# Attention and mixture of experts on one core: a second attention tile turned on VectorE, regrouped with the first by one train of sixteen transfers, in a new order of work

## The chip, the cores and the metric

One core of one Trainium2 chip runs the whole program. The metric is the time of one execution in microseconds (us) on the device, the median of several runs.

## The reference

The input `x` has 2 batches of 1024 rows of 128 numbers, all in 32-bit floats. The reference adds an attention block and then a mixture of experts to it:

```python
h = layernorm(x)                                   # over the 128 columns
q, k, v = split(h @ qkv_w.T)                       # 16 heads of 64
q, k = rope(q), rope(k)                            # u * cos + rotate_half(u) * sin
p = softmax(where(causal, q @ k.T / 8, -inf))      # for each batch and head, 1024 x 1024
x = x + (p @ v) @ out_w.T
x = x + moe(layernorm(x))                          # top 2 of 8 experts, each with a capacity
```

An expert to which more rows are sent than its capacity (320) drops all of them. The kernel counts the rows of each expert first and skips the experts' products where none of the 8 keeps its rows, which is so for this input. Nearly all the time goes into the attention.

## The kernel before

**Steps.** Two heads (a pair) of one batch make a step: 8 pairs times 2 batches, 16 steps. The 1024 queries of a step are two groups c = 0, 1 of four tiles j = 0 to 3 of 128 queries; causality leaves tile (c, j) with 4c + j + 1 blocks of 128 keys, so tile (1, 3) is the longest with 8 blocks and (1, 2) the second with 7.

**Operations.** The orders below name operations by a letter and digits; h is the head of the pair.

- `J` x: projections of queries and keys on TensorE (L959 to L967), copied out of PSUM by ScalarE (L606). `W` hf: the swap of halves for the rope, two transfers on SP's queue (L430). GpSimd multiplies and adds (L527, L537) and makes `qk_r`.
- `V` hf: projection of values (L974), copied by ScalarE (L614).
- `S` c j: scores of a tile for both heads on TensorE into `s_ps` (L992). `S` c j h on VectorE: adds the mask, takes the row maxima and moves the scores into `p_head` (L775); on ScalarE: the exponential with row sums (L625). There is one set of score banks: a tile with c = 1 takes both halves of it, so TensorE waits for the maxima of the tile before.
- `T` c j x: a part of the probabilities is turned by TensorE, up to four 128x128 blocks at a time against the identity, into a bank of PSUM (L1005), and copied into `pt` by VectorE (L783) or ScalarE (L632), whichever order names it.
- `Q` 1 j h on VectorE: the other way to turn a tile. VectorE transposes 32x32 blocks inside the SBUF (L788, `flip`) into `by_block`, and sixteen transfers on SP's queue (`X`, L432 to L439, `regroup`) move the blocks between the four groups of 32 partitions into `regrouped`. Before, only tile (1, 3) goes this way (`BLOCK_TURNED = (3,)`, L36).
- `P` c k: values product over the `pt` tiles (L1037). `Q` 1 j on TensorE: the same over `regrouped`, 128 columns at a time (L1019). Both add into `o_ps`; ScalarE copies it (`P` on ScalarE, L637), TensorE multiplies with `out_wT` (`Y`, L1053) and VectorE adds to `y` (`Y` c h, L803).
- `A` kind on SP: loads of the next pair's weights, 0 for `w_qk`, 1 for `w_v`, 2 for `w_out` (L441 to L455), in every second step.

**Order.** Each engine walks its own order string (L53 to L70). One pass of the four strings is a frame here. A name without a sign belongs to the step of the frame, `+` to the step after it, `-` to the step before it, so the frames overlap three steps. `run` (L364) emits a frame -1 with the `+` items alone, frames 0 to 15, and a frame 16 with the `-` items alone; `placed` hangs the work of the start (`XT`, `XC`, `XR`, `XL`, `XD`: the first layer norm) and of the end (`GN`, `GT`, `GC`, `GL`: the second one and the gate) on named items. An engine never leaves its order: where it has to wait, all that is behind it waits too. Semaphores count the items of each kind; `ranks` works out the counts from the strings.

**Ring.** `T`, `J`, `V` and `Y` share three banks of PSUM, `ring_ps` (L108 to L117). Each use takes the next bank in TensorE's order and waits until the use before it in that bank has been copied or added (`bank_free`, L945).

**The end.** When the last `Y` of a batch is added, VectorE takes the statistics of the second layer norm (L690, three portions: eight, four and four tiles of rows), GpSimd and VectorE normalize, TensorE turns the rows and computes the gate's logits, and VectorE and GpSimd choose the two experts and count. The second portion is four tiles of the last step.

Of the kernel before, what the change touches and what calls it, by code (L numbers as in the profile page):

```python
# [39 lines left out]

def items(text):
# [1141 lines left out]
```

## Time and profile before

| | |
|---|---|
| median of 3 runs | 557.77 us (557.76 to 561.44) |
| profiled execution | 558.51 us |
| its span, from the first to the last instruction | 556.6 us |
| mean granted TensorE clock | 0.98 |
| TensorE matmul busy | 513.7 us (92%) |
| VectorE busy | 421.2 us (76%) |
| ScalarE busy | 330.4 us (59%) |
| GpSimd busy | 252.3 us (45%) |

Busy time is the union of an engine's instructions. Matmuls overlap in the trace, so the mean length of one is longer than what it adds to the chain. "SPq" in the rows is SP's queue, where a transfer's row shows how long its issue took. L12 is line 12 of the kernel.

### The profile page before, as it was taken

The page shows a single profiled execution, that of the slowest core. Times are in us where ns is not written, and L with a number is a line of the kernel's source. Part 1 is how long each engine was busy: PE and PEld are TensorE (multiplying, and loading weights), DVE is VectorE, ACT ScalarE, POOL GpSimd, SP SyncE. Part 2 cuts the span into 40 slices and gives each one's busy share as a digit, 9 for nine tenths or more (in the row PEclk, how much of TensorE's full clock was granted, in tenths as well). Part 3 has the DMA queues.
Part 4 walks back from the last instruction along what each step waited for, and adds up shares of the span by engine and source line. Part 5 has one row for each costly group of instructions (what it writes and reads, how often), then busy time and mean ns, then how long its engine had stood idle before and what let it go on. Part 6 is the DMA issues. An engine that isn't in the chain of part 4 may idle for free.

```text
span 556.6 us, 12501 instructions
## 1 busy us (share of the span) xinstructions
PE 513.7 (92%) x3906; PEld 349.2 (63%) x3906; DVE 421.2 (76%) x1383; ACT 330.4 (59%) x752; POOL 252.3 (45%) x149
## 2 busy tenths in 40 slices
PE   1576999999999999999999999999999999999772
PEld 1344775767666666757676666667576766665652
DVE  5866677777787877778777878777787778787667
ACT  1256575857565666757575656667575766665320
POOL 2706436190907354371809172553619091730345
PEclk9998899999999999999999999999999999999995
DMA  5103222141304132231404031322304040312020
GB/s 182 76 1 119 47 89 64 39 125 48 105 11 132 39 104 47 89 72 47 113 30 120 20 123 28 108 58 84 71 38 123 30 120 10 115 44 58 19 73 3
DMA packets 25927, 39.27 MB, mean 71 GB/s; under 512 B 5936, under 2 KB 13360, under 8 KB 25904
## 3 DMA queue, kind: packets, MB, share of 16 engines
q1 hardware_dynamic: 25040, 37.77, 23.5%
q10 hardware_dynamic: 864, 1.22, 0.6%
q8 instruction: 12, 0.20, 0.2%
q14 instruction: 11, 0.09, 0.0%
HBM read 4.36 MB, written 1.05 MB: 10 GB/s over the span
## 4 chain that ended last, share of the span: by engine, by line
PE 85%; POOL 5%; DVE 5%; ACT 2%; issue 2%; DMA 1%; SPq 0%; POOLq 0%; DVEq 0%; ACTq 0%
PE s_ps L992 25%; PE ring_ps L1005 18%; PE o_ps L1037 17%; PE ring_ps L974 6%; PE o_ps L1019 5%; PE ring_ps L1053 5%; PE ring_ps L965 3%; PE ring_ps L967 2%; PE ring_ps L966 2%; DVE stats L690 1%; DVE y L803 1%; POOL r L504 1%; DMA y<-in_x 1%; ACT p_head L625 1%; POOL p_head L521 0%
## 5 line engine op out<-in xcount | busy, mean ns | idle before, releaser
L625 ACT ACTIVATE p_head<-p_head,neg_max 128x128 f32<-128x128 f32 (+7 forms) x256 | 195.1, 766 | 78.8 <-DVE neg_max L775 78.8
L775 DVE CUSTOM_DVE_ANT_0 p_head<-s_ps,mask 128x256 f32<-128x256 f32 (+7 forms) x256 | 184.7, 754 | 41.0 <-issue 40.9
L527 POOL TENSOR_TENSOR qk<-qk,cos_s 128x1024 f32<-128x1024 f32 x30 | 71.1, 2371 | 240.7 <-DMA qk_swap<-qk 240.7
L992 PE MATMUL s_ps<-qk_r 64*128 64x512 f32 (+3 forms) x768 | 151.7, 514 | 8.3 <-POOL qk_r L537 4.1
L1005 PE MATMUL ring_ps<-ident,p_head 128*128 128x128 f32 x896 | 120.3, 278 | 2.4 <-DVE pt L783 1.9
L1005 PEld LDWEIGHTS ring_ps<-ident,p_head 128*128 128x128 f32 x896 | 100.6, 142 | 18.8 <-issue 5.1
L783 DVE COPY pt<-ring_ps 128x512 f32<-128x512 f32 (+2 forms) x160 | 89.5, 593 | 26.0 <-PE ring_ps L1005 25.8
L992 PEld LDWEIGHTS s_ps<-qk_r 64*128 64x128 f32 x768 | 64.5, 189 | 64.0 <-issue 58.0
L1037 PE MATMUL o_ps<-pt,v 128*64 128x384 f32 (+3 forms) x704 | 103.5, 442 | 0.0
L1037 PEld LDWEIGHTS o_ps<-pt,v 128*64 128x64 f32 x704 | 47.7, 137 | 52.4 <-issue 44.0
L803 DVE SCALAR_TENSOR_TENSOR y<-ring_ps,inv_sum,y 128x128 f32<-128x128 f32 x256 | 72.0, 345 | 7.3 <-PE ring_ps L1053 4.8
L632 ACT ACTIVATE pt<-ring_ps 128x512 f32<-128x512 f32 (+1 forms) x96 | 51.7, 580 | 37.3 <-PE ring_ps L1005 37.2
L537 POOL TENSOR_TENSOR qk_r<-qk,qk_swap 128x1024 f32<-128x1024 f32 x30 | 70.9, 2365 | 2.5
L527 POOL TENSOR_TENSOR qk_swap<-qk_swap,sin_s 128x1024 f32<-128x1024 f32 x30 | 70.9, 2363 | 0.0
L614 ACT ACTIVATE v<-ring_ps 128x512 f32<-128x512 f32 x32 | 19.1, 598 | 53.9 <-PE ring_ps L974 53.9
L774 DVE MEMSET scored<- 128x1 f32 x256 | 15.1, 59 | 46.8 <-PE s_ps L992 46.7
L625 ACT ACTIVATION_READ_ACCUMULATOR p_head<-p_head,neg_max 128x1 f32 x256 | 48.7, 190 | 0.0
L606 ACT ACTIVATE qk<-ring_ps 128x512 f32<-128x512 f32 x64 | 38.3, 598 | 14.3 <-PE ring_ps L967 8.7
L974 PEld LDWEIGHTS ring_ps<-w_v,xnT 128*128 128x128 f32 x256 | 32.6, 200 | 17.4 <-issue 17.4
L788 DVE STREAM_TRANSPOSE by_block<-p_head 128x1024 f32<-128x1024 f32 x32 | 39.6, 1238 | 1.1 <-ACT p_head L625 1.1
L1053 PEld LDWEIGHTS ring_ps<-w_out,o_t 64*128 64x128 f32 x512 | 33.6, 188 | 8.6 <-DVE pt L783 0.8
L974 PE MATMUL ring_ps<-w_v,xnT 128*128 128x128 f32 x256 | 38.7, 297 | 0.0
(92 smaller groups left out, 374.2 us busy)
## 6 DMA issues: line engine op xcount, KB each, us to landing
qk_swap<-qk SPq DMA_DIRECT2D x64, 256.0 KB, 2.4
regrouped<-by_block SPq DMA_DIRECT2D x256, 64.0 KB, 2.0
y<-in_x SPq DMA_DIRECT2D x4, 256.0 KB, 7.7
w_qk<-in_qkv_wT SPq DMA_DIRECT2D x8, 128.0 KB, 2.1
out_y<-y SPq DMA_DIRECT2D x1, 1024.0 KB, 5.1
cos_s<-in_cos ACTq DMA_DIRECT2D x1, 512.0 KB, 5.3
sin_s<-in_sin ACTq DMA_DIRECT2D x1, 512.0 KB, 6.4
w_v<-in_qkv_wT SPq DMA_DIRECT2D x8, 64.0 KB, 1.8
```

The costliest lines, as they stand in the source:

```text
L527: pool.tensor_tensor(dst[:, hf, :, :], dst[:, hf, :, :], rotary(tab, hf), ALU.mult).then_inc(rope_part, 1)
L537: pool.tensor_tensor(qk_r[:, b % 2, hf, :, :], qk[:, hf, :, :], qk_swap[:, hf, :, :], ALU.add).then_inc(rope_ready, 1)
L625: nc.scalar.activation(rows, rows, ACT.Exp, scale=-1.0, bias=neg_max[:, n:n + 1], accum_out=row_sum[:, b % 2, c, h, j:j + 1]).then_inc(pro ...
L632: nc.scalar.activation(out_rows, in_rows, ACT.Copy).then_inc(pt_act[c], 1)
L775: nc.vector.tensor_tensor_reduce(probs[c][h][:, p_off(c, j):p_off(c, j) + w], s_bank(c, j, h)[:, 0:w], mask[:, 8 * P - w:8 * P], -1.0, 3.4 ...
L783: nc.vector.tensor_copy(out_rows, in_rows).then_inc(pt_dve[c], 1)
L803: ins = nc.vector.scalar_tensor_tensor(out=rows, in0=bank(PE_ITEM["Y", c] + (h,))[:, j * P:(j + 1) * P], scalar=inv_sum[:, c, h, j:j + 1], ...
L974: mm = nc.tensor.matmul(bank(PE_ITEM["V", hf])[:, t * P:(t + 1) * P], xnT[:, col:col + P], w_v[:, :], start=True, stop=True)
L992: mm = nc.tensor.matmul(s_bank(c, j, h)[:, 512 * hf:512 * hf + width], qk_r[rows, b % 2, c, 0, j * P:(j + 1) * P], qk_r[rows, b % 2, hf, 1 ...
L1005: mm = nc.tensor.transpose(bank(item)[:, n * P:(n + 1) * P], probs[c][h][:, o:o + P], ident[:, :])
L1037: mm = nc.tensor.matmul(o_ps[64 * h:64 * h + 64, first_col:cols], v[:, b % 2, ki, 64 * h:64 * h + 64], pt[c][:, h, ki, first_col:cols], st ...
L1053: mm = nc.tensor.matmul(bank(item + (h,))[:, j * P:(j + 1) * P], o_t[rows, c, j * P:(j + 1) * P], w_out[rows, :], start=True, stop=True)
```

## The change

Tile (1, 2) goes the way of tile (1, 3): its four parts on TensorE (T120 to T123) and their copies go, VectorE transposes it (Q120, Q121), and both tiles lie side by side in one `by_block` and one `regrouped`, so that the sixteen transfers move both: 32 rows of 960 numbers (7 + 8 blocks, two heads, 32 queries) in place of 32 rows of 512. `pt1` and the values product over it shrink to tiles (1, 0) and (1, 1), and TensorE gets a product Q12 beside Q13. All four order strings are new. SP now also increments two semaphores that nobody waits for, ahead of a train and of a load.

```diff
-BLOCK_TURNED = (3,)
-WIDE = 4 - len(BLOCK_TURNED)
-CHUNKS = {0: [(0, 2), (2, 4)], 1: [(0, 2), (2, 4), (4, 4 + WIDE)]}
+TRAINS = ((2, 3),)
+TRAIN = {j: n for n, train in enumerate(TRAINS) for j in train}
+WIDE = 4 - len(TRAIN)
+CHUNKS = {0: [(0, 2), (2, 4)], 1: [(0, 2), (2, 4), (4, 4 + WIDE)] if WIDE else []}
...
 SP_ORDER = items("""
-    W0+ W1+ A0 X30 X31 X32 X33 A1 A2
+    W0+ W1+ A0 X00 X01 A1- X02 X03 A2
 """)
...
-PE_EXTRA = {"first": placed("S01+: XT2 XT3", "V0+: XD0"), "over": placed("P14-: GT0 GT1", "Y1-: GL0 GT2 GL1")}
-ACT_EXTRA = {"first": placed("S100: XC2 XC3"), "over": placed("P1-: GC0 GC1 GC2")}
-DVE_EXTRA = {"first": placed("S000+: XR1", "S001+: XL2 XL3"), "last": placed("Y11-: GN0", "Y00: GN1")}
+PE_EXTRA = {"first": placed("S02+: XT2 XT3", "Q12: XD0"), "over": placed("P14-: GT0 GT1", "Y1-: GL0 GT2 GL1")}
+ACT_EXTRA = {"first": placed("S011+: XC2 XC3"), "over": placed("P1-: GC0 GC1 GC2")}
+DVE_EXTRA = {"first": placed("S031+: XR1", "S011+: XL2 XL3"), "last": placed("Y11-: GN0"), "over": placed("Y00-: GN1")}
...
-        pt = [sb("pt0", [P, 2, 4, 512]), sb("pt1", [P, 2, 4 + WIDE, WIDE * P])]
-        by_block = {j: sb(f"by_block{j}", [P, 4, 2, 5 + j, 32]) for j in BLOCK_TURNED}
-        regrouped = {j: sb(f"regrouped{j}", [P, 4, 2, 5 + j, 32]) for j in BLOCK_TURNED}
+        pt = [sb("pt0", [P, 2, 4, 512])] + [sb("pt1", [P, 2, 4 + WIDE, WIDE * P])] * (WIDE > 0)
+        lengths = [sum(2 * (5 + j) for j in train) for train in TRAINS]
+        by_block = [sb(f"by_block{n}", [P, 4, length, 32]) for n, length in enumerate(lengths)]
+        regrouped = [sb(f"regrouped{n}", [P, 4, length, 32]) for n, length in enumerate(lengths)]
...
-            def regroup(p, b, j, keys):
+            def regroup(p, b, n, keys):
 
                 if keys == 0:
-                    await_step(sp, pv_done[1], PV_EACH[1], p, b - 1, PV_RANK[1, "Q", j])
-                    sp.wait_ge(blocks_turned[j], at(2, p, b, 2))
+                    await_step(sp, pv_done[1], PV_EACH[1], p, b - 1, max(PV_RANK[1, "Q", j] for j in TRAINS[n]))
+                    sp.sem_inc(regroup_free, 1)
+                    sp.wait_ge(blocks_turned[n], at(2 * len(TRAINS[n]), p, b, 2 * len(TRAINS[n])))
                 for queries in range(4):
-                    sp.dma_start(regrouped[j][32 * keys:32 * keys + 32, queries, :, :, :],
-                                 by_block[j][32 * queries:32 * queries + 32, keys, :, :, :]).then_inc(blocks_moved[j], 16)
+                    sp.dma_start(regrouped[n][32 * keys:32 * keys + 32, queries, :, :],
+                                 by_block[n][32 * queries:32 * queries + 32, keys, :, :]).then_inc(blocks_moved[n], 16)
...
                 elif kind == 1 and not (isinstance(nxt, int) and nxt == PAIRS):
                     sp.wait_ge(v_done, at(2, p, b, 4))
+                    sp.sem_inc(weights_free, 1)
...
             def flip(p, b, j, h):
-                await_step(dve, blocks_moved[j], 256, p, b - 1, 256)
+                await_step(dve, blocks_moved[TRAIN[j]], 256, p, b - 1, 256)
                 dve.wait_ge(probs_ready[1], at(8, p, b, EXP_RANK[1, j, h]))
-                nc.vector.transpose(by_block[j][:, :, h, :, :].rearrange("p i k q -> p k i q"),
-                                    probs[1][h][:, p_off(1, j):p_off(1, j + 1)]).then_inc(blocks_turned[j], 1)
+                nc.vector.transpose(by_block[TRAIN[j]][:, :, blocks(j, h), :].rearrange("p i k q -> p k i q"),
+                                    probs[1][h][:, p_off(1, j):p_off(1, j + 1)]).then_inc(blocks_turned[TRAIN[j]], 1)
```

The new order strings in full, as the prediction goes through them:

```
TensorE  S12 T110- J1+ T100- J0+ T112- T031 T102- S10 T021 T111- J3+ J2+ T030 T010 S11 P10- P12- P14- V0
         V1 T020 T101 T000 S03+ S02+ Y0- S01+ P00 P02 S00+ Y1- S13+ Q13 Q12
VectorE  S030+ S031+ S020+ S011+ S021+ Y01- S010+ S001+ S000+ Y10- S130+ S131+ Y00- Y11- S121+ S120+
         Q130+ T112 T102 T031+ S101+ T021+ S100+ Q120+ Q131+ Q121+ S111+ T030+ T010+ S110+ T020+
```

In the changed kernel the code lies some lines lower, 13 from L455 on: L992 is L1005, L1005 is L1018, L1019 is L1032, L1037 is L1050.

TensorE at the end of a frame, before: the scores S13 (512 x4), V1, the transpositions T112, T110, T102 (10 blocks), Q13 over `regrouped`, and the scores S11.

```order
L992 MATMUL s_ps<-qk_r 128x512 x4
L974 MATMUL ring_ps<-w_v,xnT 128x128 x4
L1005 MATMUL ring_ps<-ident,p_head 128x128 x10
L362 REGISTER_ALU
L1016 REGISTER_ALU
L1019 MATMUL o_ps<-regrouped,v 64x128 x16
L992 MATMUL s_ps<-qk_r 128x512 x2
L992 MATMUL s_ps<-qk_r 128x256 x2
```

The same place now: the scores S00, the output Y1, the scores S13 and both products over `regrouped`; the frame ends there.

```order
L1005 MATMUL s_ps<-qk_r 128x128 x2
L1066 MATMUL ring_ps<-w_out,o_t 128x128 x8
L366 REGISTER_ALU
L1000 REGISTER_ALU
L1005 MATMUL s_ps<-qk_r 128x512 x4
L1029 REGISTER_ALU
L1032 MATMUL o_ps<-regrouped,v 64x128 x30
L382 REGISTER_ALU
L382 COMPARE_AND_BRANCH
```

The product over `regrouped` has 30 matmuls in place of 16, and no transposition stands between S13 and it.

VectorE in the middle of a frame, before, from the second maximum of S13 (1024 wide) over three copies to the first of the two transposes of tile (1, 3).

```order
L775 ISA p_head,neg_max<-s_ps,mask 128x1024
L775 ISA neg_max 128x1
L781 REGISTER_ALU
L783 COPY pt<-ring_ps 128x2x2x128
L781 REGISTER_ALU
L783 COPY pt<-ring_ps 128x2x128
L781 REGISTER_ALU
L783 COPY pt<-ring_ps 128x4x128
L362 ISA
L787 REGISTER_ALU
L788 STREAM_TRANSPOSE by_block<-p_head 128x8x4x32
```

And now, from the copy T021 over the second maximum of S10 (640 wide) to the last three of four transposes, of tiles (1, 2), (1, 3) and (1, 2).

```order
L796 COPY pt<-ring_ps 128x3x128
L787 MEMSET scored 128x1
L788 ISA p_head,neg_max<-s_ps,mask 128x640
L788 ISA neg_max 128x1
L800 REGISTER_ALU
L801 STREAM_TRANSPOSE by_block<-p_head 128x7x4x32
L800 REGISTER_ALU
L801 STREAM_TRANSPOSE by_block<-p_head 128x8x4x32
L800 REGISTER_ALU
L801 STREAM_TRANSPOSE by_block<-p_head 128x7x4x32
```

The copies have moved ahead of the transposes, and three transposes in a row release the train.

SP's queue in the second frame of a pair, before (two swaps of two transfers, the train, the branch of the loop) and now.

```order
L428 REGISTER_ALU
L430 DMA qk_swap<-qk 64x1024 x2
L428 REGISTER_ALU
L430 DMA qk_swap<-qk 64x1024 x2
L362 REGISTER_ALU
L438 DMA regrouped<-by_block 32x512 x16
L378 REGISTER_ALU
```

```order
L437 REGISTER_ALU
L439 DMA qk_swap<-qk 64x1024 x2
L437 REGISTER_ALU
L439 DMA qk_swap<-qk 64x1024 x2
L366 REGISTER_ALU
L448 DMA regrouped<-by_block 32x960 x8
L462 ISA
L464 ISA
L464 DMA w_v<-in_qkv_wT 128x128
L448 DMA regrouped<-by_block 32x960 x8
L382 REGISTER_ALU
```

The load of `w_v`, which waits for both V projections of the frame, has moved into the middle of the train.

## Rows read from the trace of the kernel before

**Rows 1.** Busy time of each engine in one frame (view by windows).

```profile
core 0: us, PE busy (x) PEld busy (x) DVE busy (x) ACT busy (x) POOL busy (x), PEclk, DMA share, GB/s
225.02:255.70 30.68, 30.68 (x242) 20.88 (x242) 23.83 (x78) 20.14 (x46) 15.36 (x8) 1.00 0.26 77
```

**Rows 2.** Chain that ended last, start and end: start us, us, what.

```profile
30.97 0.69 DVE xnT_lo L763
...
44.39 2.36 DMA qk_swap<-qk
...
71.45 1.46 PE ring_ps L1005 x12
...
501.24 2.39 PE ring_ps L1005 x18
```

**Rows 3.** The same chain inside one frame.

```profile
225.02 1.46 PE ring_ps L1005 x12
226.48 0.38 PE ring_ps L965
...
229.37 1.28 PE s_ps L992 x8
...
233.37 1.70 PE s_ps L992 x8
...
235.97 4.03 PE o_ps L1037 x28
...
245.88 2.30 PE o_ps L1037 x16
248.18 1.92 PE s_ps L992 x8
...
251.19 1.13 PE ring_ps L1005 x10
252.31 1.90 PE o_ps L1019 x32
```

**Rows 4.** Timeline of VectorE in that frame: start us, us, engine, line, operation.

```profile
235.27 1.09 DVE L775 CUSTOM_DVE_ANT_0 p_head<-s_ps,mask 128x896 f32<-128x896 f32 x1
236.28 0.09 DVE L775 DVE_READ_ACCUMULATOR2_ANT neg_max<- 128x1 f32 x1
...
252.59 1.62 DVE L783 COPY pt<-ring_ps 128x512 f32<-128x512 f32 x3
254.12 1.24 DVE L788 STREAM_TRANSPOSE by_block<-p_head 128x1024 f32<-128x1024 f32 x1
```

**Rows 5.** Timeline of VectorE in frame 0.

```profile
44.08 1.24 DVE L788 STREAM_TRANSPOSE by_block<-p_head 128x1024 f32<-128x1024 f32 x1
45.24 0.52 DVE L783 COPY pt<-ring_ps 128x384 f32<-128x384 f32 x1
```

**Rows 6.** Groups of instructions by form: count, busy us, mean ns, idle before.

```profile
L527 POOL TENSOR_TENSOR qk<-qk,cos_s 128x1024 f32<-128x1024 f32 x30 | 71.1, 2371 | 240.7 <-DMA qk_swap<-qk 240.7
...
L775 DVE CUSTOM_DVE_ANT_0 p_head<-s_ps,mask 128x640 f32<-128x640 f32 x32 | 25.2, 821 | 0.0
```

**Rows 7.** Timeline of SP's queue.

```profile
235.10 10.09 SPq L438 DMA_DIRECT2D regrouped<-by_block  x16
251.38 0.34 SPq L452 DMA_DIRECT2D w_v<-in_qkv_wT  x1
```

**Rows 8.** The page's DMA issues: count, KB each, median us to landing.

```profile
qk_swap<-qk SPq DMA_DIRECT2D x64, 256.0 KB, 2.4
regrouped<-by_block SPq DMA_DIRECT2D x256, 64.0 KB, 2.0
```

**Rows 9.** Windows inside a train and inside a swap (columns as in rows 1).

```profile
205.25:205.90 0.65, 0.65 (x6) 0.31 (x6) 0.61 (x4) 0.00 (x0) 0.57 (x2) 1.00 0.46 104
...
230.20:230.80 0.60, 0.60 (x8) 0.41 (x5) 0.00 (x0) 0.55 (x2) 0.00 (x0) 1.00 1.00 396
```

**Rows 10.** Timeline of TensorE in frame 0.

```profile
54.06 1.65 PE L992 MATMUL s_ps<-qk_r 64*128 64x128 f32 x8 [4.06 <-POOL qk_r L537]
```

**Rows 11.** Timeline of VectorE in the last frames.

```profile
532.07 0.88 DVE L690 BATCH_NORM_STATS2 stats<-y 128x6 f32<-128x128 f32 x4
```

More of the change, by code:

```diff
@@ L53 @@
 PE_ORDER = items("""
-    T122- T111- T120- J1+ J0+ J2+ T021 T121- S10 T000 T020 T100- J3+ T010 T030 S12 Y0- P10- P12-
-    P14- S00+ S01+ V0+ T101 T123 T031 S03+ S02+ Y1- P00 P02 S13+ V1+ T112 T110 T102 Q13 S11+
+    S12 T110- J1+ T100- J0+ T112- T031 T102- S10 T021 T111- J3+ J2+ T030 T010 S11 P10- P12- P14- V0
+    V1 T020 T101 T000 S03+ S02+ Y0- S01+ P00 P02 S00+ Y1- S13+ Q13 Q12
 """)
 DVE_ORDER = items("""
-    S010+ S011+ S000+ T101 S001+ T123 T031 S030+ S020+ S021+ S031+ Y10- Y11- S130+ S131+ T112 T102
-    T110 Q130+ S111+ S110+ Q131+ T021+ T121 T000+ S101+ S100+ T010+ S120+ Y01 S121+ Y00
+    S030+ S031+ S020+ S011+ S021+ Y01- S010+ S001+ S000+ Y10- S130+ S131+ Y00- Y11- S121+ S120+
+    Q130+ T112 T102 T031+ S101+ T021+ S100+ Q120+ Q131+ Q121+ S111+ T030+ T010+ S110+ T020+
 """)
 ACT_ORDER = items("""
-    T122- T111- T120- J1+ J0+ J2+ S010 S110 T020 T100- J3+ T030 S031 S101 S121 S100 V0+ P1- S120
-    S000+ S021+ S111 S020+ S001+ P0 V1+ S030+ S130+ S131+ S011+
+    S010 S021 T110- J1+ T100- J0+ S121 S120 T111- S001 J3+ J2+ S101 P1- S020 V0 V1 T000 T101 S100 P0
+    S110 S030+ S111 S011+ S130+ S131+ S000+ S031+
 """)
 SP_ORDER = items("""
-    W0+ W1+ A0 X30 X31 X32 X33 A1 A2
+    W0+ W1+ A0 X00 X01 A1- X02 X03 A2
 """)
@@ L88 @@
 FLIP_RANK = {}
-for _j in BLOCK_TURNED:
-    _own = sorted((-i[1], n, i[4]) for n, i in enumerate(DVE_ORDER) if i[0] == "Q" and i[3] == _j)
-    FLIP_RANK.update({(_j, h): n + 1 for n, (_, _, h) in enumerate(_own)})
+for _train in TRAINS:
+    _own = sorted((-i[1], n, i[3:]) for n, i in enumerate(DVE_ORDER) if i[0] == "Q" and i[3] in _train)
+    FLIP_RANK.update({key: n + 1 for n, (_, _, key) in enumerate(_own)})
 EXP_RANK = ranks(ACT_ORDER, "S")
@@ L272, in attention_moe_kernel @@
         pt_ready = [sem(f"pt_ready{c}") for c in range(2)]
-        blocks_turned = {j: sem(f"blocks_turned{j}") for j in BLOCK_TURNED}
-        blocks_moved = {j: sem(f"blocks_moved{j}") for j in BLOCK_TURNED}
+        weights_free = sem("weights_free")
+        regroup_free = sem("regroup_free")
+        blocks_turned = [sem(f"blocks_turned{n}") for n in range(len(TRAINS))]
+        blocks_moved = [sem(f"blocks_moved{n}") for n in range(len(TRAINS))]
         pt_dve = [sem(f"pt_dve{c}") for c in range(2)]
@@ L396, in chunks_under, with blocks @@
             return [n for n, (lo, hi) in enumerate(CHUNKS[c]) if lo < k1 and k0 < hi]
+        def blocks(j, h):
+            first = sum(2 * (5 + i) for i in TRAINS[TRAIN[j]] if i < j) + h * (5 + j)
+            return slice(first, first + 5 + j)
         def last_reader(c, j, x):
@@ L1020, in block_values @@
                                               v[:, b % 2, ki, 64 * h:64 * h + 64],
[L1021 removed]
+                                              regrouped[TRAIN[j]][:, :, blocks(j, h).start + ki, :], start=(ki == 0), stop=(ki == 4 + j),
                                               skip_group_check=True)
```

9 lines of the change are left out of this document (5 added, 4 removed).

## The prediction

> **What bounds the kernel now.** I first read the steady state: busy time of each engine over one frame, from one pass of the order strings to the next. [rows 1] TensorE is busy 30.68 of 30.68 us, VectorE 23.83 and ScalarE 20.14. Then the chain that ended last: frame 1 starts with its twelve transpositions at 71.45 and frame 15 at 501.24 [rows 2], so 14 full frames of (501.24 - 71.45)/14 = 30.70 us. Inside a frame the chain is TensorE alone, piece behind piece [rows 3]. So a TensorE instruction taken out shortens the frame by its own length, as long as no other engine becomes later than TensorE; and one added lengthens it. What lies before frame 1 (71.5 us) and behind the start of frame 15 (556.6 - 501.2 = 55.4) has to be read by itself.
>
> **TensorE's sum for one frame.** Removed: 14 of 56 transpositions (T120 to T123: 4+3+4+3). The first and last of the six pieces of a frame have 12 in 1.46 us and 10 in 1.13 [rows 3], 0.118 each: -1.65 us. The values product over turned tiles (P10 to P14) shrinks from 28 instructions of up to 384 columns to 24 of up to 256 (each printed matmul runs as two instructions): 9216 columns to 5632. It cost 4.03 us, 0.437 ns a column, and its narrower relative P0 2.30 us for 5120 columns, 0.449 ns [rows 3]; I take the dearer price: 2.53 us, -1.50. Added: Q12 with 28 instructions of 128 columns. Q13 is 32 of the same kind in 1.90 us [rows 3], 0.059 each: +1.66. In all -1.49, a frame of 29.21 us. The columns multiplied are the same, so the gain is the transpositions less 0.16 for narrower pieces.
>
> **VectorE and the ring.** VectorE loses three copies (10 to 7) and gains two transposes. Three copies take 252.59 to 254.12, 1.53 [rows 4]; a 1024-wide transpose holds the engine from 44.08 to 45.24, 1.16 [rows 5]; for 896 columns I take 1.03. Net +0.5, some 24.4 of 29.2: it has room on average, so the question is single deadlines. The tightest stretch is the one behind S12. S12 starts at 233.37 and takes 1.70 [rows 3]; its first maximum starts at 235.27, 0.20 later, and one maximum holds VectorE 1.01 (235.27 to 236.28) [rows 4]. In the new order VectorE then has both maxima, Q130, and copies T112, T102, T031 in a row: 0.20 + 2.02 + 1.16 + 1.53 = 4.91 us after S12's end (+0.08 until it is written). TensorE wants the ring bank of T031 back for T111, and gets there after T110, J1, T100, J0, T112, T031, T102, S10 and T021: 25 transpositions of 0.118 less the four of T111 itself, that is 21 or 2.47, two projections of 0.73 (226.48 to 229.37 holds three and six transpositions) and S10's 1.28 [rows 3]: 5.21. Margin 0.2 us. J2 wants T021's bank: 0.20 + 0.74 (a 640-wide maximum of 0.82 less the same overlap [rows 6]) + 0.52 (T021's copy [rows 5]) = 1.46 after S10, against 0.35 + 0.47 + 0.73 = 1.55. Margin 0.1. S13 against the last maximum of S00 comes to about 0.1 too. I allow 0.1 us a frame for such places: 29.3.
>
> **The train.** SP's sixteen transfers stand for 10.09 us, 0.63 each [rows 7], and one lands 2.0 us behind its issue [rows 8]. They grow from 32 rows of 2048 bytes to 32 of 3840. What holds the pace now is issuing: the DMA engines are busy 0.46 of the time at 104 GB/s, while the swap runs them at 1.00 and 396 GB/s with rows of 4096 [rows 9]. A row of 2048 takes an engine about 0.46 x 0.63/2 = 0.145 us, one of 4096 about 0.165; two rows of 3840 take 0.33, at worst (by bytes) 0.54, less than 0.63. So I take 0.63 again. Ends: 0.34, the issue of w_v [rows 7], and 0.63 x 1.875 = 1.18, all by bytes. Swap's fourfold size lands only 0.4 later [rows 8]; I keep 2.0.
> When does it start? VectorE goes on without a break after T031: S101 0.74, T021 0.44, S100 0.74, Q120 1.03, Q131 1.16, Q121 1.03, that is 10.05 after S12's end, 11.85 into the frame; 0.1 to SP, with the increment. SP's queue has the two swaps ahead (J2 is projected by 9 us) and, in every second frame, A1 in the middle: the w_v load that waits for V1 (some 16 us into the frame; the eighth transfer is issued at 17) and costs 0.35 [rows 7]. Behind A1 stand the last eight transfers and w_out. The new semaphore increments on SP show nowhere in the trace: between nothing and the 0.34 of a whole issue; I take less than 0.1, since that is about all that lies between two issues of the train, and there are two at most a frame. So the train lands at 11.95 + 10.1 + 2.0 = 24.05, with A1 24.4. TensorE reaches Q13 at 29.21 - 1.90 - 1.66 = 25.65. Hidden, with 1.2 to 1.6 us to spare; that margin is what covers it.
> The rows of 32 partitions put one more limit in sight. The Trainium skill (SBUF — State Buffer, "Door 1: The DMA port swizzle") says that 32 adjacent partitions reach only half of the DMA ports and gives 189 GB/s measured for them. By it, as an estimate, 1.97 MB need 10.4 us where issuing needs 10.1: 0.3 us of the margin, and 0.3 us once at the end. The trace has the train at 104 GB/s, under that limit, so no run yet shows it; its 396 GB/s are of a transfer over both halves.
>
> **Start and end.** Before, TensorE waited 4.06 us for the rope on GpSimd until 54.06 [rows 10], which answers to a swap that landed from 44.39 on [rows 2]. Now S03, S02, S01, S00, S13 and S12 come first. The last xnT_lo is ready at 31.66 in the trace [rows 2]; its copies on ScalarE now stand behind an exp and a maximum, 2.2 by my estimate: 33.9; the maxima of S02's second head, S01 and S00 1.7, S13 2.0, its maxima 2.5, S12 1.7 and two projections 1.5 end J0 about 43.4, and the same chain (copy, two swaps, 2.4 to land, three products of 2.37 [rows 6], 11.4 in all) lets S03 start near 54.8. The second half of the rope is 7.1 later, 61.9; then S13 1.92 [rows 3], Q13 and Q12 3.56: frame 1 at 67.4, with some loss from waits 68. That is -3.5 against 71.45 (bounds -6 and +1).
> The last frame has no next step to fill it. The train again lands 24 us in, but TensorE, without four projections (2.9) and five tiles of scores (4.5), reaches Q13 between 18 and 21: it waits. Q13 and Q12 end at 27.6; 18 transpositions and their last copies 30.7; values 33.2; the gate's first transpositions, behind GpSimd's normalization, 35.2; both outputs 37.0; VectorE's additions then bring the second-last statistics to 39.5. Before they started 532.07 - 501.24 = 30.8 into it [rows 11]. +8.7 (bounds +4 and +11).
>
> **The sum.** Against the profiled execution, 558.51 us (span 556.6 and 1.9 around it): -14 x (30.70 - 29.3) = -19.6, -3.5, +8.7: 544.1. That execution lies 0.74 above the median of 557.77, so 543.4; I say 543.
>
> **Rivals.**
> (a) VectorE stalls TensorE. If the three tight places cost 0.8 us or more a frame, frames are 30.1 and the time 558.51 - 8.4 + 5.2 - 0.7 = 554.6: no change. For it: margins of 0.1 to 0.2 rest on durations added up. Against: the wait at one place gives slack at the next.
> (b) The train becomes the bound: slower. The loop is S12 to Q121 11.95, train, Q13 and Q12 3.56, next S12. At 12.1 (12.5 with A1) it is 27.6 to 28.0 and hidden; from 13.7 on it sets the frame, and from 14.8 the kernel is no faster than before, since 14 frames must earn the 5.2 of start and end. If pace goes with bytes, 18.9 + 2.0 = 20.9, the frame is 36.4 and the time 557.8 + 14 x 5.7 + 5.2 + 8.8 for the last wait = 652. Against: engines less than half busy [rows 9], 0.4 us more for a fourfold swap [rows 8].
> (c) The change takes nothing off TensorE, because narrow products run at their weight loads. Then frames stay 30.7 and the ends make it 563. Against: Q13 has the narrowest products, at 0.059 us [rows 3].
> (d) Start and end cost nothing net: 538. It lies inside the range.
>
> **How the numbers follow.** The forecast with (d) has 0.79, times of 533 to 552. (a) has 0.11, 552 to 563; (c) 0.02, half of it on either side of 563; (b) has 0.08. A measurement of this kernel tells about 1% from no change, so faster is below 552.2 and slower above 563.3. The range for 8 in 10: down to 533 (frames of 29.2, start -6, end +4 give 535, less 2 for the tight places being priced too dear), up to 557, which takes in most of (a).
>
> **What would show it.** Right: frames of 29.2 to 29.5 in the chain, TensorE without idle time in them, 0.63 us an issue in the train, the last train landing before Q13 by over 1 us in full frames, frame 1 near 68, a TensorE wait before the last Q13 of 3 to 6 us. Wrong: TensorE waiting for a copy or maximum of VectorE (a), or for the regrouped tile in every frame (b), frames near 30.7 without waits (c).

## The result and the profile after

The changed kernel takes 551.59 us (median of four, 551.05 to 552.21) where the kernel before took 557.96 beside it: a ratio of 0.9872, 95% interval 0.9832 to 0.9912. It is 1.3% faster: the direction and the range held, but of the 14.8 us predicted 6.4 came. The profiled span went from 556.6 to 549.7 us, 6.9 us less, and splits as the prediction did: in front of frame 1, 14 full frames, and what lies behind the start of frame 15.

First the full frames. Busy time of each engine in one of them, and in the part of another that holds a train (view by windows, columns as in [rows 1]):

```profile
218.56:247.76 29.20, 29.14 (x252) 20.33 (x251) 24.16 (x78) 19.13 (x46) 15.38 (x8) 1.00 0.43 110
231.00:241.00 10.00, 9.94 (x85) 6.72 (x83) 6.65 (x27) 3.96 (x9) 9.84 (x6) 1.00 0.86 189
```

A frame is 29.20 us and 99.8% of it is TensorE; VectorE has 24.16 of it, where some 24.4 were summed. During the train the DMA engines are busy 0.86 of the time at 189 GB/s, where [rows 9] had 0.46 and 104. The chain inside that frame answers to [rows 3]:

```profile
218.63 1.71 PE s_ps L1005 x8
...
222.76 1.13 PE ring_ps L1018 x10
...
226.79 0.43 PE ring_ps L978
...
230.04 2.53 PE o_ps L1050 x24
...
235.31 0.06 issue
...
244.41 3.43 PE o_ps L1032 x60
```

It is TensorE piece behind piece again. The narrower values product takes 2.53 us, as predicted, and Q13 with Q12 3.43 (3.56 predicted). Two small things are to be seen: the first product of the projection J2 takes 0.43 where the others take 0.23, and there is a gap of 0.06 among the transpositions. Both are read here as waits for a ring bank; an experiment below (turns_back) prices them. SP's queue in the same frame, and the page's line on the train (answering [rows 7] and [rows 8]):

```profile
230.58 10.11 SPq L448 DMA_DIRECT2D regrouped<-by_block  x16
```

```profile
regrouped<-by_block SPq DMA_DIRECT2D x256, 120.0 KB, 2.3
```

The train starts 11.95 us into the frame (11.95 predicted), keeps its pace of 0.63 us an issue with rows nearly twice as long, and a transfer lands 2.3 us after its issue began. The last one so lands 230.58 + 15 x 0.634 + 2.3 = 242.4, and TensorE wants it at 244.41: 2.0 us to spare. In the next frame the load of `w_v` lies in the middle of the train; there the last transfer lands near 272.2 and Q13 starts at 273.61, which leaves 1.4.

Now the chain at the start and at the end of the span (answering [rows 2] and [rows 10]):

```profile
35.09 0.69 DVE xnT_lo L776
...
44.10 2.51 PE s_ps L1005 x8
...
50.29 2.38 DMA qk_swap<-qk
...
67.08 1.99 PE s_ps L1005 x8
...
72.49 1.71 PE s_ps L1005 x8
...
481.66 1.70 PE s_ps L1005 x8
...
516.89 1.06 PE s_ps L933 x8
517.96 1.09 PE ring_ps L1066 x16
519.05 1.37 issue
520.42 1.18 PE ring_ps L1066 x16
...
523.91 0.89 DVE stats L703 x4
...
530.26 1.10 PE s_ps L933 x4
...
532.04 1.89 PE s_ps L939 x8
533.95 0.20 DVE g_max L729
```

Frame 1 starts at 72.49 in place of 71.45 (1.0 later; 3.5 earlier was predicted). Frames follow at (481.66 - 72.49)/14 = 29.23. Behind the start of frame 15 lie 549.7 - 481.66 = 68.0 us in place of 55.4: 12.6 more, 8.7 predicted. 1.0 - 20.6 + 12.6 = -7.0, the difference of the spans but for rounding. TensorE's own timeline of the opening shows where its part went (columns as in [rows 10]):

```profile
30.70 1.23 PE L1005 MATMUL s_ps<-qk_r 64*128 64x256 f32 x4
36.32 0.80 PE L1005 MATMUL s_ps<-qk_r 64*128 64x128 f32 x4 [4.40 <-DVE neg_max L788]
37.74 3.78 PE L1005 MATMUL s_ps<-qk_r 64*128 64x512 f32 x8 [0.62 <-DVE neg_max L788]
44.10 2.51 PE L1005 MATMUL s_ps<-qk_r 64*128 64x512 f32 x8 [2.58 <-DVE neg_max L788]
46.54 0.80 PE L978 MATMUL ring_ps<-xnT_hi,w_hi 128*128 128x512 f32 x1
47.14 0.63 PE L979 MATMUL ring_ps<-xnT_lo,w_hi 128*128 128x512 f32 x1
```

Between idle stretches of 4.40, 0.62 and 2.58 us, S13 takes 3.78 us, where the same piece takes 1.99 at 67.08; S12 takes 2.51 in place of 1.70, and a product of a projection 0.43 (start to start) in place of 0.23. This is TensorE at half its pace. (The windows here print a granted clock of 1.00 up to 44 us, so the pace is read from durations; the last section comes back to this.)

The kernel before also began at half its pace, but had left it when its S13 came. Its timeline of TensorE in the same stretch:

```profile
29.41 1.92 PE L974 MATMUL ring_ps<-w_v,xnT 128*128 128x128 f32 x8
31.72 2.06 PE L992 MATMUL s_ps<-qk_r 64*128 64x512 f32 x8 [0.39 <-DVE xnT_lo L763]
35.56 1.99 PE L992 MATMUL s_ps<-qk_r 64*128 64x512 f32 x8 [1.78 <-DVE neg_max L775]
```

Its V0 takes 1.92 here, and V1, from 37.48 on, 1.16; S13, at 35.56, takes 1.99. It worked from 27.65 to 33.8 with one pause of 0.39. In the new order V0 and V1 have lost their `+` and so are gone from the opening, and TensorE stands still from 31.9 to 36.3.

### The profile page after: what moved, and what is told of

Its sections match the earlier page's. It is cut to its first block, busy times and chain, and to the rows that moved or that the text cites. A ratio compares the mean times of both kernels' runs of the same rounds, so it can differ in the third digit from the quotient of the medians.

```text
span 549.7 us, 12621 instructions
## 1 busy us (share of the span) xinstructions
PE 492.5 (90%) x4066; PEld 341.6 (62%) x4066; DVE 426.4 (78%) x1367; ACT 315.6 (57%) x736; POOL 253.4 (46%) x149
## 4 chain that ended last, share of the span: by engine, by line
PE 82%; POOL 6%; DVE 6%; issue 4%; ACT 1%; DMA 1%; SPq 0%; POOLq 0%; DVEq 0%; ACTq 0%
PE s_ps L1005 25%; PE ring_ps L1018 14%; PE o_ps L1050 13%; PE o_ps L1032 9%; PE ring_ps L1066 5%; PE ring_ps L987 5%; PE ring_ps L978 3%; PE ring_ps L980 3%; PE ring_ps L979 3%; DVE y L816 1%; POOL qk_r L550 1%; POOL qk L540 1%; POOL qk_swap L540 1%; PE s_ps L933 1%; DVE qk_r L856 1%
## 5 line engine op out<-in xcount | busy, mean ns | idle before, releaser
L638 ACT ACTIVATE p_head<-p_head,neg_max 128x512 f32<-128x512 f32 (+7 forms) x256 | 195.3, 765 | 31.1 <-DVE neg_max L788 31.1
L788 DVE CUSTOM_DVE_ANT_0 p_head<-s_ps,mask 128x512 f32<-128x512 f32 (+7 forms) x256 | 186.6, 754 | 31.6 <-issue 31.5
L1005 PE MATMUL s_ps<-qk_r 64*128 64x512 f32 (+3 forms) x768 | 158.7, 525 | 10.4 <-DVE neg_max L788 8.5
L1005 PEld LDWEIGHTS s_ps<-qk_r 64*128 64x128 f32 x768 | 66.8, 190 | 67.6 <-issue 57.2
L1018 PE MATMUL ring_ps<-ident,p_head 128*128 128x128 f32 x672 | 95.0, 278 | 2.4 <-ACT pt L645 1.2
L1018 PEld LDWEIGHTS ring_ps<-ident,p_head 128*128 128x128 f32 x672 | 75.5, 141 | 24.0 <-issue 11.8
L1050 PE MATMUL o_ps<-pt,v 128*64 128x256 f32 (+3 forms) x640 | 79.5, 395 | 0.7 <-ACT pt L645 0.7
L796 DVE COPY pt<-ring_ps 128x512 f32<-128x512 f32 (+2 forms) x112 | 63.7, 602 | 21.2 <-PE ring_ps L1018 21.1
L801 DVE STREAM_TRANSPOSE by_block<-p_head 128x1024 f32<-128x1024 f32 x64 | 71.5, 1155 | 0.0
L1050 PEld LDWEIGHTS o_ps<-pt,v 128*64 128x64 f32 x640 | 43.1, 136 | 39.8 <-issue 24.8
L1032 PEld LDWEIGHTS o_ps<-regrouped,v 128*64 128x64 f32 x960 | 52.1, 137 | 13.2 <-issue 12.4
L1032 PE MATMUL o_ps<-regrouped,v 128*64 128x128 f32 x960 | 55.9, 274 | 1.6 <-DMA regrouped<-by_block 1.6
L619 ACT ACTIVATE qk<-ring_ps 128x512 f32<-128x512 f32 x64 | 38.1, 596 | 10.1 <-PE ring_ps L980 8.3
L787 DVE MEMSET scored<- 128x1 f32 x256 | 15.1, 59 | 31.9 <-PE s_ps L1005 31.3
L1066 PE MATMUL ring_ps<-w_out,o_t 64*128 64x128 f32 x512 | 34.7, 274 | 2.4 <-issue 2.4
```

Of the source, the lines that this page charges most:

```text
L638: nc.scalar.activation(rows, rows, ACT.Exp, scale=-1.0, bias=neg_max[:, n:n + 1], accum_out=row_sum[:, b % 2, c, h, j:j + 1]).then_inc(pro ...
L788: nc.vector.tensor_tensor_reduce(probs[c][h][:, p_off(c, j):p_off(c, j) + w], s_bank(c, j, h)[:, 0:w], mask[:, 8 * P - w:8 * P], -1.0, 3.4 ...
L796: nc.vector.tensor_copy(out_rows, in_rows).then_inc(pt_dve[c], 1)
L801: nc.vector.transpose(by_block[TRAIN[j]][:, :, blocks(j, h), :].rearrange("p i k q -> p k i q"), probs[1][h][:, p_off(1, j):p_off(1, j + 1 ...
L1005: mm = nc.tensor.matmul(s_bank(c, j, h)[:, 512 * hf:512 * hf + width], qk_r[rows, b % 2, c, 0, j * P:(j + 1) * P], qk_r[rows, b % 2, hf, 1 ...
L1018: mm = nc.tensor.transpose(bank(item)[:, n * P:(n + 1) * P], probs[c][h][:, o:o + P], ident[:, :])
```

## The experiments

All are timed against the kernel before on their own chip; the ratio is to that. Frame 1 and the last part are read from each trace: the start of frame 1, and the time from the start of frame 15 (by TensorE's timeline) to the end of the span. These three columns come from one profile a kernel: four kernels with the same opening (the changed kernel, end_gate, end_output, end_busy) have frame 1 from 72.25 to 73.37, and four with the same end (the changed kernel and the three of the opening) have 68.1 to 70.0 behind frame 15. The kernel before had medians from 557.96 to 559.48 beside them, so differences of medians are good to some 1.5 us.

| kernel | median us | ratio, 95% interval | frame 1 at | frame | behind frame 15 |
|---|---|---|---|---|---|
| changed kernel | 551.59 | 0.9872 (0.9832 to 0.9912) | 72.42 | 29.20 | 68.1 |
| start_copies | 548.18 | 0.9799 (0.9765 to 0.9833) | 69.41 | 29.20 | 70.0 |
| start_busy | 546.63 | 0.9773 (0.9740 to 0.9806) | 67.30 | 29.21 | 68.2 |
| start_project | 547.38 | 0.9788 (0.9750 to 0.9825) | 66.43 | 29.21 | 69.4 |
| end_gate | 547.37 | 0.9787 (0.9755 to 0.9820) | 72.25 | 29.21 | 64.9 |
| end_output | 541.51 | 0.9677 (0.9644 to 0.9710) | 73.37 | 29.20 | 59.2 |
| end_busy | 551.10 | 0.9846 (0.9819 to 0.9873) | 73.17 | 29.21 | 66.9 |
| turns_back | 567.49 | 1.0154 (1.0115 to 1.0194) | 73.14 | 30.23 | 68.9 |
| train_twenty | 564.60 | 1.0093 (1.0059 to 1.0127) | 73.62 | 29.5 and 30.1, the first three 30.5 to 30.7 | 69.8 |
| both_ends | 537.39 | 0.9603 (0.9571 to 0.9635) | 67.01 | 29.21 | 59.6 |
| both_busy | 535.88 | 0.9586 (0.9562 to 0.9610) | 64.93 | 29.21 | 59.5 |

**The opening.** Three kernels ask what made frame 1 late: the place of the copies, TensorE's pace, or the way over swap and rope.

start_copies:

```
-ACT_EXTRA = {"first": placed("S011+: XC2 XC3"), ...
-DVE_EXTRA = {"first": placed("S031+: XR1", "S011+: XL2 XL3"), ...
+ACT_EXTRA = {"first": placed("S030+: XC2 XC3"), ...
+DVE_EXTRA = {"first": placed("S031+: XR1", "S020+: XL2 XL3"), ...
```

> Edit: in the opening alone ScalarE's four copies of the last two normalized groups stand behind the exp of the longest short row (S030) in place of the exp of S011, and VectorE's two xnT_lo in front of the maximum of S011. Theory A (the copies' place): in the trace the first copy waits until 32.95 though the transpositions end at 29.9 and 30.8; with the new place the last xnT_lo is written near 32.6 in place of 35.78, the block S00 starts near 33.8 (was 36.32), S13 near 35.2 (was 37.74), and as everything up to the swap follows from there, frame 1 starts near 70.0 in place of 72.49 and the time is 549. If frames or the end change too, that is not foreseen. Theory B (the pace of TensorE in the opening decides: S13 takes 3.78 us there and 1.99 in the steady state): S13 still takes over 3 us and frame 1 comes at most 2.5 earlier. Theory C (GpSimd's normalization until 28.7 and its rope set frame 1): no change, 72.5 and 551.6.

Frame 1 came 3.0 us earlier, though S13 still took 3.78: what stands in front of it moved by what the copies gained. The time fell by 3.4. The half pace was not touched, and so theories A and B both keep a share here. In this profile the half pace also came earlier at the end (last section).

start_busy (DU is a number of unread products):

```
-PE_EXTRA = {"first": placed("S02+: XT2 XT3", "Q12: XD0"), ...
+PE_EXTRA = {"first": placed("S02+: DU7 XT2 XT3", "S01+: DU16", "S00+: DU2", "S13+: DU8", "Q12: XD0"), ...
...
+    for _ in range(item[2]):
+        nc.tensor.matmul(ring_ps[:, 2, :], w_hi[:, 0:P], xnT_hi[:, 0:512], start=True, stop=True)
```

> Edit: 33 projections of 512 columns into an unused bank, whose result nobody reads, are put on TensorE into its four idle stretches of the opening (7 at 25.6, 16 at 31.9, 2 at 37.1, 8 at 41.5 us). The output is the reference's. Theory B (pace): a 512-wide product takes 0.43 us in the opening up to 48 us, behind idle time, and 0.24 later; without idle time S13 takes 2.0 in place of 3.78, S12 1.7 in place of 2.51, the two projections 1.5 in place of 2.5. That is 3.6 us off the way to the swap: frame 1 near 69 and a time of 548. If the products do not speed up, the 33 cost 14.2 us against 14.6 of idle time, and frame 1 comes 0 to 2 us later. Theory A (the copies' place decides): S13 starts no earlier, no gain beyond what the pace gives. Theory C (GpSimd sets frame 1): 551.6.

TensorE's timeline of start_busy in the same stretch:

```profile
27.86 0.60 PE L933 MATMUL o_ps<-ident,p_head 128*128 128x128 f32 x4
...
28.82 0.70 PE L1005 MATMUL s_ps<-qk_r 64*128 64x256 f32 x4
...
35.80 1.99 PE L1005 MATMUL s_ps<-qk_r 64*128 64x512 f32 x8
...
40.37 1.77 PE L1005 MATMUL s_ps<-qk_r 64*128 64x512 f32 x8 [0.54 <-DVE neg_max L788]
42.07 0.50 PE L978 MATMUL ring_ps<-xnT_hi,w_hi 128*128 128x512 f32 x1
```

With 33 products more, all of them useless, TensorE gets through the opening earlier: S13 takes 1.99, S12 1.77, and the transpositions and S01 are quicker too, so that the last xnT_lo is written at 34.1 without any copy being moved. The second projection is done at 43.6 and frame 1 starts at 67.3, 5.1 us earlier; the time falls by 5.0. These are the prediction's own steps, 33.9, 43.4 and 68, which thus hold for a TensorE at full pace. Not all of the 5.1 is shown to be pace: the transpositions wait for GpSimd's normalization, which ended at 27.59 in this run and at 28.74 after the change, and so they start 0.9 earlier. The pace accounts for the larger part of the miss at the start; the place of the copies (theory A) costs time as well, as start_copies shows.

start_project (it holds the edit of start_copies too, and is shown against the changed kernel; JE is a projection of the second step, or its copy, taken early and left out of frame 0):

```
-PE_EXTRA = {"first": placed("S02+: XT2 XT3", "Q12: XD0"), ...
+PE_EXTRA = {"first": placed("S02+: XT2 XT3", "S01+: JE1 JE0", "S13+: JE3 JE2", "Q12: XD0"), ...
-ACT_EXTRA = {"first": placed("S011+: XC2 XC3"), ...
+ACT_EXTRA = {"first": placed("S030+: XC2 XC3 JE1 JE0", "S130+: JE3 JE2"), ...
...
```

> Edit, on top of start_copies: the four projections of the second step, with their copies on ScalarE, are taken in the opening, two ahead of S00 and two behind S13, instead of behind S12 and T100 of frame 0; frame 0 leaves them out. Theory C (the way projection, copy, swap, GpSimd's rope sets frame 1, so it has to start early): the swap starts some 14 us earlier than in the trace after the change, both halves of the rope are ready near 53 and nothing waits for GpSimd any more. What is late next is VectorE, which took 25.0 us from the end of S12 to frame 1 in start_copies: S12 ends near 41.5, frame 1 starts near 66 (72.49 after the change, 69.48 in start_copies) and the time is 545. Theory B (pace alone): the two projections fill TensorE's idle time ahead of S13, which then takes 2.0 in place of 3.78; without that, S12 ends 2.5 later and frame 1 is near 68.5. Theory G (VectorE's chain in frame 0 sets frame 1 and the rope was hidden beside it): frame 1 no earlier than S12's end plus 25.0.

S12 ended at 41.4 and frame 1 started at 66.4, 25.0 later, as theories C and G say together: with the projections early no piece waits for GpSimd's rope, and VectorE's chain is late next. S13 took 1.99, since the projections kept TensorE busy ahead of it. The time gained less than the start did, 4.2 us, because the last part took 69.4 in place of 68.1.

**The end.** Three kernels ask what holds the second-last statistics and the tail.

end_gate:

```
-PE_EXTRA = {... "over": placed("P14-: GT0 GT1", "Y1-: GL0 GT2 GL1")}
+PE_EXTRA = {... "over": placed("Y1-: GT0 GT1 GL0 GT2 GL1")}
```

> Edit: behind the last step the gate's first eight transpositions stand behind the two outputs in place of ahead of them. Theory D (the outputs wait behind the gate, which waits 2.24 us for GpSimd): Y0 starts at 514.7 in place of 517.96 (in the clock of the trace after the change), Y1 at about 517 once VectorE has taken Y0's second head, the second-last statistics at 520.6 in place of 523.91, and all behind them follows: 3.3 us less, 548.3. Theory E (the tail is bound by the gate's own chain, GpSimd's first normalization and the logits): the statistics come earlier but the end does not, 551.6. Theory F (TensorE's pace is what the end lost): the last products still take 1.88 us for eight, where they took 1.07 before the change, and at most 1.3 us of the end's 3.9 can come back by it.

The statistics started at 520.68 (523.91 after the change) and the span ended at 546.5, 3.2 us earlier; the time fell by 4.2. So the outputs did stand behind the gate, which waits for GpSimd, and all behind them follows: theory D. The gap of 1.37 us between the two outputs stayed: the second output's bank waits for VectorE's addition of the first.

end_output (its core; the gate's order as in end_gate). YE0 is the first half's output of the last step, into two banks of s_ps, and YA0 the addition of its first head; both are left out of the next frame:

```
+PE_EXTRA = {... "last": placed("Y1-: YE0"), ...
-DVE_EXTRA = {... "over": placed("Y00-: GN1")}
+DVE_EXTRA = {... "over": placed("Y01-: YA0 GN1")}
...
```

> Edit: in the last step alone the output of the first half (Y0), whose values stand from 502.6 on, is taken ahead of the last two turned tiles instead of behind their values, into two free score banks; VectorE adds it behind its last two copies, the statistics follow at once, and the gate's transpositions stand behind the last output. Theory D: Y0 lies in the wait for the train (503.7 to 505.3) and costs nothing; additions and statistics run from 511.5 to 515.1, GpSimd's second normalization follows its first at 516.8 and ends at 521.4 in place of 530.1, and the chain behind it comes 8.7 earlier: 543. Theory E (the tail is bound by the last output and the last statistics, not by the second-last): only what Y1 gains, some 5 us: 546 to 547. Theory F (pace): the products behind it stay at twice their usual length, and the gain is the same as under D or E, less up to 1 us.

The chain of end_output, last frames:

```profile
514.85 0.89 DVE stats L703 x4
...
516.17 1.58 DVE ve L707
...
525.90 0.20 DVE g_max L729
```

From the start of frame 15 (482.54) to this maximum of the gate are 43.4 us; after the change they were 533.95 - 481.59 = 52.4. That is 9.0 less (8.7 expected), and the time is 541.5, the ratio 0.9677. So the tail hangs on the second-last statistics, and the end lost most by the place of the last step's first output. The kernel before took that output right behind its last turned tiles:

```profile
528.44 1.16 PE L1053 MATMUL ring_ps<-w_out,o_t 64*128 64x128 f32 x16
529.53 4.10 PE L1037 MATMUL o_ps<-pt,v 128*64 128x384 f32 x28
533.56 1.09 PE L920 MATMUL s_ps<-ident,qk 128*128 128x128 f32 x8
```

The values of the second half and the gate's first transpositions came after it, while VectorE was already at the statistics (532.07). The new order has the output behind both, and in VectorE's string the addition Y10 of the second output stands ahead of Y00, so that the statistics wait for both outputs.

end_busy: 49 unread products (DS and DO, by the bank they go to) in TensorE's idle stretches behind the last step.

```
+PE_EXTRA = {... "over": placed("P14-: DS9 GT0 GT1", "Y0-: DS5", "Y1-: GL0 DO24 GT2 DO2 GL1 DO9")}
...
```

> Edit on the changed kernel: 49 products of 512 columns that nobody reads are put into TensorE's idle stretches behind the last step (9 ahead of the gate's first transpositions, 5 between the two outputs, 24, 2 and 9 around the last two groups of logits). The output is the reference's. Theory F (pace): in the trace after the change the granted clock falls to 0.50 at about 523, and the gate's third group of transpositions takes 1.09 us for four and its logits 1.88 for eight; kept busy, they take 0.6 and 1.07 as before the change, 1.3 us less on the chain: 550.3. The runs also differ less from one another, as the fall comes at 514 in one profile (start_copies, outputs of 2.08 us) and at 523 in another (1.16). Rival: the end is set by VectorE and GpSimd alone and the pace is hidden: 551.6. If the products run at half pace, 24 of them take 10 us in an idle stretch of 6.4 and the end comes up to 4 later: 555.

TensorE's timeline of end_busy, to be read against 530.26 and 532.04 above:

```profile
524.18 5.75 PE L938 MATMUL o_ps<-xnT_hi,w_hi 128*128 128x512 f32 x24
531.13 0.63 PE L933 MATMUL s_ps<-ident,qk 128*128 128x128 f32 x4 [1.20 <-POOL qk L534]
...
532.44 1.06 PE L943 MATMUL s_ps<-w_gate,xnT 128*128 128x8 f32 x8 [0.22 <-ACT xnT L608]
```

And the windows of the two kernels over the same stretch, the changed kernel first, then end_busy (the eighth figure, behind POOL's, is the granted clock):

```profile
523.00:530.00 7.00, 0.88 (x5) 0.78 (x4) 5.11 (x28) 0.00 (x0) 3.97 (x8) 0.50 0.36 102
530.00:534.00 4.00, 2.96 (x12) 2.50 (x12) 0.05 (x1) 0.74 (x2) 1.08 (x2) 0.50 0.31 87
```

```profile
523.00:530.00 7.00, 6.92 (x36) 5.58 (x36) 5.97 (x31) 0.00 (x0) 3.11 (x8) 1.00 0.22 67
530.00:534.00 4.00, 2.65 (x17) 2.17 (x18) 0.43 (x3) 0.75 (x3) 1.95 (x2) 1.00 0.51 145
```

Idle, TensorE is granted 0.50, its level of 1.2 GHz, and eight logits take 1.88 us; kept busy it is granted 1.00, 2.4 GHz, and they take 1.06. From the second-last statistics to the end of the span are 549.3 - 524.77 = 24.5 us, as many as before the change (556.6 - 532.07 [rows 11]), and 549.7 - 523.91 = 25.8 after it. By the times the two kernels are not told apart (0.9846 and 0.9872 with overlapping intervals): this rests on the trace. The Trainium skill (TensorE: Matmul & The Clock Gate, "Part 1: The HAM clock gate (the "warmup" mystery)") says that an idle TensorE runs at 1.2 GHz and a busy one at 2.4. The traces agree in the durations, with 0.43 against 0.23 us for a product of 512 columns and 1.88 against 1.06 for eight logits.

**The frames.** Two kernels test the prediction's sum for the steady state.

turns_back:

```
-    mm = nc.tensor.transpose(bank(item)[...], probs[c][h][:, o:o + P], ident[:, :])
+    for _ in range(2 if c == 0 and j >= 2 else 1):
+        mm = nc.tensor.transpose(bank(item)[...], probs[c][h][:, o:o + P], ident[:, :])
```

> Edit: the 14 transpositions of the tiles T020, T021, T030 and T031 are made twice, into the same place, so that TensorE has as many in a frame as before the change. The output is the reference's. Theory H (TensorE alone sets the frame, each transposition 0.118): frames of 30.86 in place of 29.21, 14 of them 23.1 us, the frames at either end up to 3 more: 575 to 578. Theory I (VectorE or the train stand at nearly the same length, so that the frame gains only part of what TensorE gains): frames grow by less than 1.4.

Frames of 30.23: 1.02 more and not 1.65. The chain of one frame, two of its pieces:

```profile
228.69 1.53 PE ring_ps L1019 x14
...
233.43 0.24 PE ring_ps L978
```

Four transpositions more cost 0.40 (1.13 to 1.53), three cost 0.32, four 0.44; but J2's first product falls from 0.43 to 0.24, and 12 transpositions behind the values take 1.31 where 9 took 1.26 with their gap. So 14 transpositions are 1.5 us of work, and 0.46 of it fills waits that the changed kernel has in every frame, by their places waits for ring banks. Theory H (30.86, 575 us) did not come: frames grew by less than 1.4, as theory I said. Of the 1.65 us expected, 1.02 showed.

train_twenty:

```
-    sp.dma_start(regrouped[n][..., queries, :, :], by_block[n][..., keys, :, :])
+    for part in ((slice(0, 15), slice(15, 30)) if queries == 3 else (slice(0, 30),)):
+        sp.dma_start(regrouped[n][..., queries, part, :], by_block[n][..., keys, part, :])
```

> Edit: a quarter of the train's transfers are cut into two of half the size: 20 issues for the same bytes. Theory J (the train is bound by issuing, 0.63 us each, and decides once it lands later than 25.65 us into the frame): the last issue ends 11.83 + 12.7 = 24.5 into the frame (24.9 where the load of w_v lies between), it lands 2.3 later at 26.8 to 27.2, Q13 and Q12 take 3.43, so frames are 30.4 and 30.8 in place of 29.21, 14 of them +19, the last wait +2.5: 573, slower than before the change. Theory K (pace goes with bytes, or the spare time is larger than the 1.2 to 1.6 us predicted): frames stay at 29.2 and the time at 551.6.

The chain of one frame at the end of its train (the last transfer's issue begins at 249.04 and lies inside its 1.96):

```profile
248.40 0.59 SPq L449
249.04 1.96 DMA regrouped<-by_block
251.04 3.50 PE o_ps L1033 x60
```

The train decides here: the chain runs over VectorE, SP's issues and the last transfer, in frames of 29.5 and, where the load of w_v lies between, 30.1; 564.6 us, slower than before the change (ratio 1.0093). Same bytes, four issues more: the pace is 0.63 us an issue (theory J). The expected 573, with frames of 30.4 and 30.8, was too much by about one issue a frame: a landing time counts from the start of an issue, so the last issue's 0.63 lies inside it. The halved transfer at the end also lands in 2.0 and not 2.3.

**Together.** both_ends has start_project and end_output in one kernel.

> Edit: start_project and end_output together. Theory: start and end are apart, so their gains add: 541.5 less what start_project brings (6 by theory C), 535 to 536. If both gains came from one thing (the state of TensorE's clock in the whole run), they do not add and the time stays above 539.

537.4, a ratio of 0.9603. The gains of the two, 4.2 and 10.1 us below 551.6, add to what both bring, 14.2: start and end are two causes. The 535 to 536 expected had counted on 6 us from start_project, which brought 4.2.

both_busy adds 23 unread products to it:

```
+PE_EXTRA = {"first": placed("S02+: DU6 XT2 XT3", ...), ... "over": placed("Y1-: GT0 GT1 DO3 GL0 DO3 GT2 DO2 GL1 DO9")}
...
```

> Edit: both_ends with 23 such products in idle time of TensorE: 6 in the opening ahead of the transpositions of the third group, 17 around the gate's groups at the end. Theory: in the opening the transpositions and the first two early projections take half as long, S00 comes 0.7 earlier; at the end the third group's logits take 1.0 in place of 1.85, 0.9 less. 537.4 in both_ends less 1.6: 535.8. Rival: VectorE's order in the opening (the sine half before the maxima of S02) sets S00, and only the end gains: 536.5.

The time came out as expected, by another way: frame 1 starts 2.1 earlier (0.7 expected; GpSimd's normalization ended 1.2 earlier in this profile, at 27.40 against 28.57), and the last part gains nothing (59.5 against 59.6; the eight logits on the chain still take 1.85 us, and only the last eight, at 522.81, take 1.03). At 535.9 it has the lowest time, 4.1% under the kernel before and 2.9% under the changed one by the two ratios, but is not told apart from both_ends, which does without the useless work: 0.9586 and 0.9603, with overlapping intervals.

## Why the prediction was right and wrong

- **Frames.** Right: 29.20 against 29.21 by sum and 29.3 with the allowance. It gave 20.6 us for the predicted 19.6. Two errors inside it cancel: a transposition costs 0.107 to 0.11 and not 0.118 (0.15 for 14 of them), and Q12 took 1.53 where 1.66 was added. That the sum came out to 0.01 is luck; that TensorE's work sets the frame is not.
- **VectorE and the ring** (rival a). Not 0.8 us a frame, but not free either: by turns_back 0.46 us are waits, by their places for ring banks, one of them at J2, a place named with a margin of 0.1. The sum of 29.21 took durations from [rows 3], which held such waits as well.
- **The train** (rival b). Right in start (11.95) and pace (0.63); it lands at 23.8 and not 24.05, for a landing time of 2.3 in place of 2.0, less the last issue that was counted twice. Spare time 2.0 us, and 1.4 with the load of `w_v`, where 1.6 and 1.2 were predicted. train_twenty shows that beyond it the train is the bound. The Trainium skill (SBUF — State Buffer, "Door 1: The DMA port swizzle") gives 189 GB/s measured for 32 adjacent partitions. The trace has the same figure over the window, but issuing alone would give about as much (120 KB every 0.63 us), so no run shows it as a limit: the pace did not change, and only the landing grew, by 0.3 us.
- **Rival c** is out: values product and Q12 cost what columns and instructions say.
- **Start.** The step that failed: "S13 2.0, ... S12 1.7 and two projections 1.5 end J0 about 43.4". The three took 3.78, 2.51 and 2.5, 3.6 us too long together, and J0 ended at 49.05. The durations were those of steady frames; the new order leaves TensorE idle in the opening, and it ran at half its pace until 48 us. The step ahead of it, the last xnT_lo at 33.9, came at 35.78, another 1.9: GpSimd's normalization ended at 28.74 where it had ended at 27.61 before, and S01 took 1.23 where start_busy has 0.70. Behind J0 the way to frame 1 took 23.4 where 24.6 had been allowed. start_busy, with TensorE kept busy, reaches 43.6 and 67.3. +1.0 instead of -3.5 is 4.5 us of the miss.
- **End.** The step that failed is the one behind "the gate's first transpositions, behind GpSimd's normalization, 35.2; both outputs 37.0". 35.2 was met (516.89 - 481.66), but the outputs ended at 39.9: the eight transpositions themselves, 1.07, were not in the sum, the outputs took 2.27 in place of 1.8, and a wait of 1.37 for a bank lies between them. The statistics so came at 42.25 and not 39.5. Behind them the prediction took the tail as unchanged; it grew by 1.26, the transpositions and logits at 1.2 GHz (1.10 for 0.64, 1.89 for 1.07). 12.6 in place of 8.7 is 3.9 us, beyond the bound of 11. The wait before the last Q13 was 1.64 us and not 3 to 6; it costs nothing by itself, as Q13 starts there when the train has landed.
- **Sum.** 4.5 + 3.9 - 1.0 (the frames) = 7.4 us of the 8.6 between 543 and 551.6. The rest: the prediction took 0.74 off for a profiled execution above its median and rounded down by 0.4, and the profiled execution after (551.52) lies at its median. Rival (d), ends that cost nothing, is out: they cost 13.6 net.

## What to carry to other kernels

An order of work made for the loop also sets the pieces at its two ends, where the other engines' work is no longer hidden behind TensorE and TensorE has gaps: read those pieces as a kernel of their own, and price TensorE there both at the durations of steady frames and at twice those. List what stands in the queue ahead of the instruction that the tail hangs on; here one output and the gate's place cost 9 of the 20.6 us that the frames earned, and an order of its own for the last step gave them back. A landing time counts from the start of an issue, so a train of n takes n - 1 issues and one landing.

## What the runs showed of the hardware

- More work made the kernel faster: 33 products without use in the opening brought 5.0 us, of which up to 0.9 may be GpSimd's earlier end.
- The granted clock in a window is not enough to see the pace: in the changed kernel 37.7 to 41.6 prints 1.00 while S13 takes 3.78 us, and in start_copies the windows 30 to 40 print 0.50 with the same 3.78. Durations of the same piece are the safer sign. The windows of the changed kernel, and then that of start_copies:

```profile
37.70:39.60 1.90, 1.86 (x4) 0.84 (x6) 0.00 (x0) 0.00 (x0) 0.00 (x0) 1.00 0.00 0
39.60:41.60 2.00, 1.92 (x6) 0.34 (x2) 0.02 (x1) 0.00 (x0) 0.00 (x0) 1.00 0.00 0
```

```profile
30.00:40.00 10.00, 6.18 (x19) 2.24 (x17) 4.44 (x22) 2.39 (x7) 0.00 (x0) 0.50 0.00 0
```

- The clock does not fall at the same place each time: in start_copies, with the same end as the changed kernel, the outputs took 2.08 us each in place of 1.16 (granted 0.65 between 514 and 518, against 1.00 between 515 and 520 in the changed kernel), and the last part 70.0 us in place of 68.1.
- VectorE's small additions can grow beside GpSimd: the one behind the statistics took 1.58 us in end_output, beside GpSimd's normalization and ending with one of its instructions at 517.7, and 0.18 in the changed kernel.
